# First-layer norm with compacted variances, spread rates and a later end of the picking

### What does this kernel compute?

```python
def _ln_c(v, eps=1e-6):                      # over the channels of a pixel
    m = jnp.mean(v, axis=1, keepdims=True)
    s = jnp.var(v, axis=1, keepdims=True)
    return (v - m) / jnp.sqrt(s + eps)

# _L0_conv_ref(xn, ...), an involution with dilation 2
t = jnp.einsum('oc,bchw->bohw', w1, x)       # 16 channels
t = relu((t - mean) * rsqrt(var + EPS) * in_gamma + in_beta)   # mean, var over all pixels
wgt = jnp.einsum('oc,bchw->bohw', w2, t) + b2                  # 9 weights for each channel
out = (wgt * patches).sum(axis=2)            # patches: nine shifted copies of the input

# _L0_ffn_ref(_ln_t(tokens), ...): 64 experts, each picks 8 tokens of an image
probs = softmax(x @ gate_w.T + gate_b, axis=tokens)
vals, idx = top_k(probs, 8)
pooled = einsum('bked,bke->bed', gathered rows, vals)   # then a small MLP, scattered back

x = x + _L0_conv_ref(_ln_c(x), ...)
t = tokens(x); t = t + _L0_ffn_ref(_ln_t(t), ...)
# layer 1: x + up/down filters of _ln_c(x), then tokens + top-2 of 8 experts of _ln_t(tokens)
```

### Which lines change?

The variances of four tiles (a quad) go with 32 output columns each into four groups of 32 partitions of one bank, and one root serves the four. A DMA takes one partition of each group (4x512) and lays it out as 128x16 (`compact`), VectorE takes the reciprocal of 128x16, and a second DMA lays it out as 4x512 again (`widen`). Four matmuls with K=4 (`spread`) put each tile's rates on all 128 partitions. ScalarE copies three of them to SBUF for GpSimd's scaling, VectorE scales the fourth tile straight from PSUM. The four reductions run together, two quads later. The end of the picking (means, variances and weighting of the picked rows, the transpose of the pooled rows), the exponentials and the roots of the rows' variances are moved into the first quad of the next main pass; the indirect loads of the rows stay in the norm stage. The loop over the images is turned round accordingly, and buffers in SBUF and PSUM are laid out anew.

```diff
-T_LAG, RING = 7, 8
-EXP_AT, ROW_AT = 18, 24
+SPREADS = 3
...
-            square = [prod[:, 5 + u, :] for u in range(2)]
+            square = [prod[:, 5 + q, :] for q in range(4)]
             psum_in = tb("psum_in", [128, 2, 4, TILE])
-            std_ring = psum_in[:].rearrange("p a k t -> p (a k) t")
+            std4 = [psum_in[:, 0, k, :] for k in range(2)]
+            rstd4 = [psum_in[0:4, 0, 2 + k, :] for k in range(2)]
+            spread_r = [psum_in[:, 1, q, :] for q in range(SPREADS)]
+            std_c = pair("std_c", [128, TILE // 32])
             x1 = pair("x1", [128, TILE])
             x1T = pair("x1T", [128, ROWS, C])
...
-            rows = prod[0:E0, 0:2, :].rearrange("e a (k c) -> e (a k) c", c=C)
-            rows_sq = prod[0:E0, 2:4, :].rearrange("e a (k c) -> e (a k) c", c=C)
+            rows, rows_sq = (spill[0:E0, 2 * TILE + k * K0 * C:2 * TILE + (k + 1) * K0 * C]
+                             .rearrange("e (k c) -> e k c", c=C) for k in range(2))
...
-            pooled = prod[0:E0, 7, 128:256]
-
-            centre_ps = bank[0:2]
-            var_ps = bank[2:4]
-            t_ps = [duo[1][:, u] for u in range(2)]
-            rb2_ps = [duo[0][:, u] for u in range(2)]
-            mom_ps = [bank[u][:, 0:1] for u in range(2)]
+            pooled = x_in[0][0:E0, 0:C]
             acc_ps, xT_ps, raw_ps, tf_ps = bank
-            turn_ps = duo[0][:, 0, 0:128]
-            pool_ps = duo[0][:, 0, 0:E0]
+            centre_ps = [duo[0][:, u] for u in range(2)]
+            spread_ps = [duo[1][:, u] for u in range(2)]
+            t_ps, var_ps = bank[0], bank[3]
+            rb2_ps = [bank[1 + u][:] for u in range(2)]
+            mom_ps = [duo[0][:, u, 0:1] for u in range(2)]
+            turn_ps = bank[1][:, 0:128]
+            pool_ps = bank[3][:, 0:E0]
...
+                    def compact(b, s):
+                        sp.wait_ge(std_kept, done(b * QUADS + s))
+                        settle(sp, passed)
+                        if not (isinstance(b, int) and b * QUADS + s < 2):
+                            sp.wait_ge(mv_rstd[s % 2], times(b, s) - 16)
+                        settle(sp, passed)
+                        sp.dma_start(std_c[s % 2][:], std4[s % 2][0:128:32, :].rearrange("q (a f) -> q a f", f=TILE // 32))\
+                          .then_inc(mv_std[s % 2], 16)
+                    def widen(b, s):
+                        sp.wait_ge(rstd_ready, done(b * QUADS + s))
+                        settle(sp, passed)
+                        sp.wait_ge(spread_ready, done(b * TILES + 4 * s - 5))
+                        settle(sp, passed)
+                        sp.dma_start(rstd4[s % 2].rearrange("q (a f) -> q a f", f=TILE // 32), std_c[s % 2][:])\
+                          .then_inc(mv_rstd[s % 2], 16)
+                    def feed(b, before):
+                        first(b)
+                        for s in range(QUADS):
+                            for m in range(4 * s + 4, min(4 * s + 8, TILES)):
+                                load_x(b, m)
+                            if s == 0 and before is not None:
+                                keep_r(before)
+                            compact(b, s)
+                            if s == 0 and before is not None:
+                                read_r(before)
+                            widen(b, s)
...
-                    first(0)
-                    for m in range(4, TILES):
-                        load_x(0, m)
+                    feed(0, None)
+                    main(0)
                     with sp.Fori(0, B - 1) as b:
-                        main(b)
-                        first(b + 1)
-                        pass_r(b)
-                        for m in range(4, TILES):
-                            load_x(b + 1, m)
+                        feed(b + 1, b)
+                        main(b + 1)
                         settle(sp, passed)
-                    main(B - 1)
-                    pass_r(B - 1)
...
-                    def variance(b, m):
...
+                    def variance(b, s):
+                        pe.wait_ge(squared, done(b * TILES + 4 * s + 3))
+                        pe.wait_ge(std_kept, done(b * QUADS + s - 1))
+                        for q in range(4):
+                            mm = t.matmul(var_ps[32 * q:32 * q + 32, :], mean_mat[:, 0:32], square[q],
+                                          start=True, stop=True)
+                        mm.then_inc(varied, 1)
+                    def spread(b, s, q):
+                        n = (b * QUADS + s) * SPREADS
+                        pe.wait_ge(mv_rstd[s % 2], times(b, s))
+                        if q == 0:
+                            pe.wait_ge(spread_kept, done(n - SPREADS + 2))
+                        elif q == 1:
+                            pe.wait_ge(scaled_last, done(b * QUADS + s - 1))
+                        else:
+                            pe.wait_ge(spread_kept, done(n + q - 2))
+                        t.matmul(spread_ps[q % 2][:], ident[0:4, q:q + 1].to_broadcast([4, 128]), rstd4[s % 2], start=True, stop=True)\
+                         .then_inc(spread_ready, 1)
+                    def reduce(b, s):
+                        pe.wait_ge(scaled, done((b * QUADS + s) * SPREADS + SPREADS - 1))
+                        pe.wait_ge(scaled_last, done(b * QUADS + s))
+                        pe.wait_ge(t_kept, done(b * QUADS + s - 1))
+                        for q in range(4):
+                            mm = t.matmul(t_ps[32 * q:32 * q + 32, :], w1rep[:, 0:32], inner(4 * s + q),
+                                          start=True, stop=True)
+                        mm.then_inc(t_done, 1)
+                    def normalise(b, before):
+                        for s in range(QUADS + 2):
+                            def rate(k):
+                                if before is not None and s in (2, 3):
+                                    spread_rstd(before, 8 * (s - 2) + 2 * k, 2)
+                            if s < QUADS:
+                                centre(b, 4 * s)
+                                centre(b, 4 * s + 1)
+                            if s == 0 and before is not None:
+                                turn_rstd(before)
+                            rate(0)
+                            if 0 <= s - 2:
+                                reduce(b, s - 2)
+                            rate(1)
+                            if s < QUADS:
+                                centre(b, 4 * s + 2)
+                                centre(b, 4 * s + 3)
+                            rate(2)
+                            if 0 <= s - 1 < QUADS:
+                                spread(b, s - 1, 0)
+                                spread(b, s - 1, 1)
+                            rate(3)
+                            if s < QUADS:
+                                variance(b, s)
+                            if 0 <= s - 1 < QUADS:
+                                spread(b, s - 1, 2)
+                                spread(b, s - 1, 3)
...
+                            if late is not None and first_quad(g) and q == 3:
+                                turn_pooled(late)
...
+                    def centre(b, m):
 
                         n = b * TILES + m
-                        if m == 0:
...
+                        act.wait_ge(centred, done(n))
+                        a.activation(inner(m), grid(centre_ps[m % 2][:]), ACT.Copy)
+                        act.wait_ge(varied, done(b * QUADS + m // 4 - 1))
+                        a.activation(square[m % 4], centre_ps[m % 2][:], ACT.Square).then_inc(squared, 1)
+                    def deviate(b, s):
+                        act.wait_ge(varied, done(b * QUADS + s))
+                        a.activation(std4[s % 2], var_ps[:], ACT.Sqrt, bias=eps6[:]).then_inc(std_kept, 1)
+                    def keep_spread(b, s, q):
+                        n = (b * QUADS + s) * SPREADS + q
+                        act.wait_ge(spread_ready, done(b * TILES + 4 * s + q))
+                        act.wait_ge(scaled, done(n - SPREADS))
+                        a.activation(spread_r[q], spread_ps[q % 2][:], ACT.Copy).then_inc(spread_kept, 1)
 
                     def keep_t(b, s):
 
-                        act.wait_ge(t_done, done(b * TILES + 4 * s + 3))
-                        a.activation(t_all[:, s, :], t_ps[s % 2], ACT.Copy).then_inc(t_kept, 1)
-
-                    def end_normalise(b):
-                        for s in range((TILES - T_LAG - 5) // 4 + 1, QUADS):
-                            keep_t(b, s)
+                        act.wait_ge(t_done, done(b * QUADS + s))
+                        a.activation(t_all[:, s, :], t_ps[:], ACT.Copy).then_inc(t_kept, 1)
+                    def normalise(b):
+                        act.wait_ge(mul_done, done(b * TILES * UNITS - 1))
+                        act.wait_ge(acc_ready, done(b * TILES - 1))
+                        act.wait_ge(border, 1)
```

(212 more changed lines are left out.)

91 lines of the change are left out of this document (31 added, 60 removed).

### What does the profiler show before the change?

How to read it: one execution, slowest core, us unless ns; L and a number is a source line. 1 busy time by engine, 2 the same in 40 slices (tenths; PEclk the granted TensorE clock), 3 DMA queues, 4 the chain that set the end, 5 groups by cost and what they waited for, 6 DMA issues and landing times.

```text
span 9548.8 us, 196305 instructions
## 1 busy us (share of the span) xinstructions
PE 8448.9 (88%) x55984; PEld 4958.0 (52%) x56104; DVE 7180.0 (75%) x15993; ACT 4825.3 (51%) x13746; POOL 3049.4 (32%) x2338
## 2 busy tenths in 40 slices
PE   5978879788797769998998998998998998998999
PEld 1323323233232257656656756755855855854865
DVE  7888888888888726776676686687687677677677
ACT  3445445454444425554564564564565555555555
POOL 3755738466484660130130030031031022022013
PEclk8988889898898859999999998998998998999999
DMA  1423324233242360110010010010010011011000
GB/s 51 123 73 105 94 70 128 65 112 89 78 119 67 96 192 14 41 59 6 35 62 11 23 66 18 15 66 26 9 65 33 0 63 43 0 54 52 1 35 36
DMA packets 612562, 547.94 MB, mean 57 GB/s; under 512 B 55377, under 2 KB 478833, under 8 KB 612017
## 3 DMA queue, kind: packets, MB, share of 16 engines
q1 hardware_dynamic: 570208, 470.45, 16.2%
q10 hardware_dynamic: 36864, 67.13, 1.8%
q0 software_dynamic: 5120, 6.34, 0.2%
HBM read 242.98 MB, written 204.24 MB: 47 GB/s over the span
## 4 chain that ended last, share of the span: by engine, by line
PE 55%; DVE 4%; ACT 1%; issue 1%; DMA 0%; POOL 0%; SPq 0%; DVEq 0%; POOLq 0%
PE duo L1745 18%; PE duo L1610 10%; PE bank L1649 8%; PE bank L1595 5%; PE bank L1733 4%; PE bank L1732 4%; PE bank L1711 2%; DVE stat_all L1900 2%; PE bank L1694 1%; PE duo L1614 1%; ACT dnc L1795 1%; PE bank L1656 1%; PE bank L1702 0%; DVE acc L2130 0%; DMA tok<-img 0%
## 5 line engine op out<-in xcount | busy, mean ns | idle before, releaser
L1872 POOL TENSOR_TENSOR dnc<-dnc 128x1024 f32<-128x1024 f32 x256 | 600.3, 2345 | 5041.9 <-ACT dnc L1852 5041.9
L1745 PE MATMUL duo<-experts,xh 128*128 128x512 f32 x4096 | 1956.0, 617 | 14.0 <-DVE acc L2130 9.6
L1852 ACT ACTIVATE dnc<-duo,gate_std 128x128 f32<-128x128 f32 x4096 | 1168.9, 369 | 771.6 <-PE duo L1745 712.8
L1924 DVE SCALAR_TENSOR_TENSOR act_in<-act_in 128x532 f32<-128x532 f32 x1024 | 730.0, 713 | 671.4 <-ACT act_in L1779 671.4
L1745 PEld LDWEIGHTS duo<-experts,xh 128*128 128x128 f32 x4096 | 738.9, 195 | 864.2 <-issue 595.9
L719 PE MATMUL bank<-psum_in,ident 128*128 128x512 f32 x2048 | 1070.6, 606 | 20.3 <-DVE x L1059 11.9
L1610 PE MATMUL duo<-up_mat,upc 128*128 128x266 f32 x4096 | 1084.4, 393 | 4.2
L2130 DVE SCALAR_TENSOR_TENSOR acc<-duo,gate_std,acc 128x128 f32<-128x128 f32 x3072 | 1059.1, 345 | 24.4
L947 POOL TENSOR_TENSOR psum_in<-prod 128x512 f32<-128x512 f32 x768 | 956.5, 1274 | 253.8 <-DVE prod L1069 253.7
L1069 DVE TENSOR_TENSOR prod<-duo,xn 128x1024 f32<-128x1024 f32 x768 | 893.6, 1218 | 78.1 <-PE duo L709 60.2
L1779 ACT ACTIVATE act_in<-duo,bias_g 128x532 f32<-128x532 f32 x1024 | 721.4, 704 | 407.9 <-PE duo L1610 407.9
(11 more groups left out here) (284 smaller groups left out, 14530.3 us busy)
## 6 DMA issues: line engine op xcount, KB each, us to landing
x_res<-in_x SPq DMA_DIRECT2D x384, 256.0 KB, 2.7
xT_dram<-x1T SPq DMA_DIRECT2D x256, 256.0 KB, 2.7
x_dram<-x1T SPq DMA_DIRECT2D x256, 256.0 KB, 3.0
img<-x_dram SPq DMA_DIRECT2D x128, 512.0 KB, 4.0
tok<-img SPq DMA_DIRECT2D x128, 512.0 KB, 3.5
out<-res ACTq DMA_DIRECT2D x256, 256.0 KB, 2.0
x_in<-in_x SPq DMA_DIRECT2D x128, 256.0 KB, 2.6
first_w<-in_L_ffn_weight SPq DMA_DIRECT2D x64, 256.0 KB, 3.0
```

Source lines behind the costliest of these rows:

```text
L1745: mm = t.matmul(exp_ps[q % 2][:, h, :], xh[p][:, q // ROWS, q % ROWS * 128:q % ROWS * 128 + 128], experts[:, 4 * h:4 * h + 4, :].rearrange ...
L1852: ins = a.activation(ya[k][:, q % ROWS, e - DVE_EXPERTS, :], exp_ps[q % 2][:, e // 4, (e % 4) * 128:(e % 4) * 128 + 128], ACT.Copy, scale= ...
L1924: v.scalar_tensor_tensor(out=z, in0=z, scalar=SLOPE, in1=z, op0=ALU.mult, op1=ALU.max)\
```

### How long did it take before?

| quantity | value |
|---|---|
| median time | 9558.52 us |
| profiled execution | 9550.42 us, span 9548.8 us |
| PE busy | 8448.9 us (88%) |
| VectorE (DVE) busy | 7180.0 us (75%) |
| ScalarE (ACT) busy | 4825.3 us (51%) |
| GpSimd (POOL) busy | 3049.4 us (32%) |
| reciprocals of 128x512 (L1005) | 256 of 3316 ns, 836.9 us |
| load `x_in<-in_x`, issue to landing | 256 KB, 2.6 us |
| mean granted TensorE clock | 0.921 |

### What was predicted before the run?

VectorE was taken to bound the first layer's norm stage, then matmuls: 164 to 119 us saves 45 us, less 9 us in the main pass, 36 us for seven images, plus some 5 us; predicted 9,300 us, range 9,195 to 9,410 us.

### Did it help?

The kernel now needs 1.1% more time.

The changed kernel takes 9667.16 us (median of four runs, 9656.39 to 9670.83) against 9558.35 us of the kernel before in the same session: a ratio of 1.0113, 95% interval 1.0099 to 1.0127. It is slower by 1.1%, where 9,300 us was forecast.

The account below looks back on a forecast made before the run.

Parts of the forecast that it names:

- The forecast's rival: First layer's norm stage: quads run serially, 21 us each; stage about 175 us, kernel about 9,650 us; slower given 0.04.
- VectorE bounds the norm stage before, and the matmuls bound it after: First layer between main passes: VectorE's 104.8 us of reciprocals go, it needs some 60 us, and matmuls become the limit.
- Four matmuls into different column groups at the price of one: Norm stage, TensorE: such matmuls overlap, so a quad's four variances cost about 1.1 us, its four reductions the same.
- The norm stage at 119 us: Between main passes: 93 us for eight quads, opening 4, last quad's drain 18, channel moments 4; 45 us less than 164.
- A quiet quad: Norm stage matmuls of one quad: 10.4 us at full clock, about 13 us by stage means, 11.6 us taken.
- The transfers' chain: Norm stage: two transfers at about 2.6 us each, root and reciprocal make 6 to 7 us, hidden by one quad's lag.
- Nine us back in the main pass: First quad of main pass, VectorE almost full: ten us of pooling work moved there give 9 us back.
- 257 us: First layer's gain: 36 us for each of seven images, 252 us, and some 5 us for image 0.

### Why was the forecast wrong?

The forecast was 9,300 us, 258 us less than before, worked out wholly inside the first layer. The kernel became 109 us slower.

**The main cause: VectorE's loop over the experts in the second layer moved in the instruction stream.** The change leaves VectorE with 58 instructions fewer ahead of that loop, whose body has 312. In the changed kernel VectorE stands for about 4 us at each jump back of the loop and for about 1 us shortly behind it, 48 times each, 236 us in all (186.7 and 49.7 us); TensorE's matmuls of the experts wait 175.7 us for VectorE, and the second layer takes 261 us more (6192.7 against 5931.3 us). With 58 idle instructions added once ahead of the second layer, and nothing else altered, the gaps went, that wait of TensorE fell to 9.6 us, the layer took 5942.1 us and the kernel 9418.83 us, 1.5% faster than before. With 198 idle instructions added to the kernel before, which put its loop where the changed one has it counted modulo 256, the same gaps came up and it took 9827.03 us. With 230 added to the changed kernel the gap at the jump was back and it took 9603.53 us: it is the place that counts, not the number. The packets of an instruction queue go with it: 247 and 253 (kernel before, changed kernel with 58 more) against 485, 487 and 480 (changed kernel, the same with 230 more, kernel before with 198 more), about five more for each jump. That the engine waits for fetched code is read from these packets and from the places; no row names what ended the waits.

This is what the Trainium skill states in "Runtime: NRT & Kernel Launch", section "Instruction fetch mechanics": code is refilled in blocks of 256 instructions, and a taken branch whose target is not in the current window of two blocks forces a fetch before execution goes on. The runs agree: with blocks of that size a body of 312 instructions fits two in some places and needs three in others. The same section calls the crossing of a block by straight code mostly hidden. Counted in such blocks, and with the second gap taken for a border, it was hidden where it lay about 36 instructions behind the jump, and cost about 1 us where it lay about 10 behind.

**The step that failed** is the bound of the change: the sum put the second layer at no change and gave no reason, and it became 261 us longer. The forecast's rival, a serial norm stage of 175 us and a kernel of 9,650 us, did not occur; the outcome is near its time only by chance. That time is not its own sum either: 11 us more for seven stages make about 9,635 us, and with the nine us back in the main pass about 9,700 us.

**VectorE bounds the norm stage before, and the matmuls bound it after: right.** With the reciprocals of 128x512 gone (eight of 128x16 take 2.0 us for an image), VectorE is busy for 47 of 128 us and TensorE for 117, where VectorE had 152 of 164 us before. Busy time of each engine and granted clock in the norm stage of before and then of after, and in stretches of the latter (columns: stretch, length, PE, PEld, DVE, ACT, POOL, granted clock, DMA share, GB/s):

```profile
433.50:597.40 163.90, 122.24 (x214) 32.59 (x214) 151.59 (x98) 68.12 (x111) 44.62 (x44) 0.79 0.18 53
```

```profile
426.10:554.30 128.20, 116.51 (x277) 34.08 (x277) 47.17 (x71) 58.50 (x105) 35.17 (x35) 0.69 0.26 71
```

```profile
443.00:471.00 28.00, 27.45 (x56) 7.55 (x56) 5.99 (x10) 9.90 (x17) 5.93 (x6) 0.58 0.25 74
471.00:487.00 16.00, 16.00 (x41) 4.70 (x40) 6.60 (x11) 7.31 (x13) 3.40 (x4) 0.71 0.25 67
487.00:499.00 12.00, 12.00 (x33) 3.54 (x32) 10.11 (x4) 7.25 (x13) 2.54 (x4) 0.78 0.31 89
...
512.00:536.00 24.00, 24.00 (x64) 6.75 (x64) 6.43 (x18) 14.48 (x26) 15.62 (x17) 0.79 0.23 57
```

**Four matmuls into different column groups at the price of one: right.** In TensorE's timeline of this stage the eight records of four variances take 1.06 us at the full level of the clock (2.4 GHz), two centrings (four records) 1.98 us, and at half the level (1.2 GHz) 1.94 and 3.78 us:

```profile
435.97 1.06 PE L705 MATMUL bank<-prod,mean_mat 128*32 128x512 f32 x8 [1.33 <-ACT prod L883]
436.96 1.98 PE L698 MATMUL duo<-x_in,center 128*128 128x512 f32 x4
...
446.90 1.94 PE L705 MATMUL bank<-prod,mean_mat 128*32 128x512 f32 x8
448.77 3.78 PE L720 MATMUL duo<-psum_in,ident 4*128 4x512 f32 x4
452.48 3.78 PE L698 MATMUL duo<-x_in,center 128*128 128x512 f32 x4
456.19 1.03 PE L846 MATMUL bank<-spill,sel 6*128 6x512 bf16 x2
```

**The norm stage at 119 us: too short, about 130 us were measured.** A quiet quad was priced well: the scalings by VectorE start 12.2 to 12.5 us apart (487.27, 499.49, 511.98 us), 11.6 us were forecast. The two steps ahead of these took 18.9 and 15.8 us (452.58 to 471.43 to 487.27 us), 11.5 us more than the forecast has for two quads, which is about the whole miss. Left out of the sum were the 16 spreads of the logits' rates (L846, 6.0 us), which share TensorE with these two quads; and the granted clock there was 0.58 from 443 to 471 us and 0.71 from 471 to 487 us, with TensorE busy for 27.45 of 28 us and for all of 16 us. The transfers' chain was sized and hidden as forecast: from the end of the first quad's variances to its first spread it took 6.5 us (437.0 to 443.5 us; 6 to 7 us were forecast, by a load of 256 KB where these move 8 KB), and TensorE waited 2.7 us in all for `widen`. The stage therefore saves 36 us for an image, not 45.

**Nine us back in the main pass: too little, 16 us were measured** (239.4 us before, 255.6 us after, the last image; 239.1 and 237.8 us for image 0, which has nothing late to do). VectorE's own late work there is about 11 us (10.7 us of instructions in the pass of image 1, of which ten were forecast); the rest is likely TensorE held up by it, since in the whole kernel it waits 85.9 us for VectorE's `x1` instead of 11.9 us. No run took the late work away alone. So 20 us are gained for each of seven images, not 36: the first layer gave 148 us instead of 257 us. By itself that puts the kernel at 9,410 us (9558.35 - 148.1), at the very end of the forecast's range; with the gaps removed it stood at 9418.83 us, of which 4.8 us are the idle instructions and 11 us a second layer that is still longer than before, for a reason that no run shows.

### What carries over to other kernels?

A change that adds or removes instructions moves every later loop of that engine in its instruction stream, and a loop body longer than one block and shorter than two may then lie over three; price that before the gain, by counting instructions up to the loop and its length. When untouched code becomes slower, look for waits on "issue" whose number equals the passes of a loop, and at the packets of the instruction queues; then add idle instructions ahead of the loop. A gain in one stage that is shared out over an engine with several duties should be summed over all its duties there: here 16 small matmuls and a reduced clock took back a fifth of it.

### What did the runs show of the hardware?

- Where VectorE's loop of 312 instructions lay badly, each jump back cost it about 4 us (186.7 us / 48 = 3.9 us), with about five packets more on an instruction queue. A second gap shortly behind the jump cost 1.0 us (49.7 / 48) at two places of the loop, 256 instructions apart, and was gone with the loop 230 instructions behind the first of them.
- Idle instructions were worth 2.6% of the changed kernel's time: 58 idle instructions, which delayed the second layer by 4.8 us, took 248 us off (9667.16 to 9418.83 us).
- TensorE had a granted clock of 0.58 over 28 us of the norm stage in which it was busy for 27.45 us, and two centrings took 3.78 us there against 1.98 us at the full level.
